# Attention scores: the maximum as bias of the exponential, and six more C products on GpSimd

## The diff under test

The subtraction of the maximum on VectorE is dropped. VectorE now writes only the maximum of each 64 columns, with its sign turned, and ScalarE's exponential reads the scores from PSUM, 64 columns at a time, with that value as bias. The bank of the scores is therefore handed back by ScalarE. Six units (14, 15, 44, 48, 56, 60) are added to the C products of GpSimd, 27 of 64 instead of 21. On TensorE, U1 and U2 go one group earlier. Two entries of the step tables move by one.

```diff
-SHIFT_AT = (1, 14, 17, 20, 34, 36, 44, 46)
+SHIFT_AT = (1, 14, 17, 19, 34, 36, 44, 46)
-EXP_AT = (4, 16, 19, 22, 36, 39, 46, 48)
+EXP_AT = (4, 16, 19, 21, 36, 39, 46, 48)
 BEHIND = {
-    4: ("PV0", "T2", "U0"), 5: ("PV1", "U1", "T3", "PV2"), 6: ("U2", "PV3", "U3", "S4"), 7: ("XD", "S5", "T4"),
+    4: ("PV0", "T2", "U0", "U1"), 5: ("PV1", "T3", "PV2", "U2"), 6: ("PV3", "U3", "S4"), 7: ("XD", "S5", "T4"),
-POOL_C = (0, 1, 4, 8, 12, 16, 17, 18, 20, 21, 24, 25, 28, 29, 30, 32, 33, 34, 36, 40, 52)
+POOL_C = (0, 1, 4, 8, 12, 14, 15, 16, 17, 18, 20, 21, 24, 25, 28, 29, 30, 32, 33, 34, 36, 40, 44, 48, 52, 56, 60)
             def exp_pair(j, products, pr):
-                products.taken(act, f"S{pr}")
-                nc.scalar.activation(prob[:, pr % 2], prob[:, pr % 2], ACT.Exp).then_inc(p_ready, 1)
+                act.wait_ge(max_ready, j * PAIRS + (pr + 1))
+                if pr >= 2:
+                    products.ready(act, f"T{pr - 2}")
+                for a in range(2 * SUB):
+                    cols = slice(a * T, a * T + T)
+                    ins = nc.scalar.activation(prob[:, pr % 2, cols], products.bank(f"S{pr}")[:, cols], ACT.Exp, bias=smax[:, pr % 2, a:a + 1])
+                ins.then_inc(products.taken_sem(f"S{pr}"), 1)
-            def shift_scores(j, products, pr):
+            def largest_scores(j, products, pr):
                 products.ready(vec, f"S{pr}")
                 sc = products.bank(f"S{pr}").rearrange("p (a m) -> p a m", m=T)
-                link(v.tensor_reduce(smax[:, pr % 2], sc, AX_X, ALU.max))
                 if pr >= 2:
-                    products.ready(vec, f"T{pr - 2}")
-                v.tensor_tensor(prob[:, pr % 2].rearrange("p (a m) -> p a m", m=T), sc,
-                                smax[:, pr % 2].unsqueeze(2).broadcast_to([P, 2 * SUB, T]), ALU.subtract).then_inc(products.taken_sem(f"S{pr}"), 1)
+                    products.taken(vec, f"S{pr - 2}")
+                v.tensor_reduce(smax[:, pr % 2], sc, AX_X, ALU.max, negate=True).then_inc(max_ready, 1)
             def turn_probs(j, products, pr):
-                pe.wait_ge(p_ready, j * PAIRS + (pr + 1))
+                products.taken(pe, f"S{pr}")
```

More of the change, by code:

```diff
@@ L214, in build @@
         emptied = [sem("emptied0"), sem("emptied1"), sem("emptied2")]
-        p_ready = sem("p_ready")
+        max_ready = sem("max_ready")
         y_ready, o_ready = sem("y_ready"), sem("o_ready")
@@ L927, in attention_step @@
                 if k in SHIFT_AT:
-                    shift_scores(a, products, SHIFT_AT.index(k))
+                    largest_scores(a, products, SHIFT_AT.index(k))
                 for part in range(4):
@@ L1226 @@
 VEC_DONE = VEC_GATE + 8 + 8 + 4 + 4 + IC + 2
-VEC_AHEAD, VEC_ATTENTION, VEC_MIDDLE = 1, PAIRS + 4, 2 + IC * (TAPS - 2)
+VEC_AHEAD, VEC_ATTENTION, VEC_MIDDLE = 1, 4, 2 + IC * (TAPS - 2)
 def vec_steps_before(i):
```

## What the kernel has to compute

```python
# layer 0
xn = layer_norm(x);  q, k, v = projections of xn, 16 heads of 16
att = softmax(einsum('bnhl,bmhl->bnmh', q, k) + mask, over m)
y = einsum('bnmh,bmhl->bnhl', att, v)
x = x + silu(layer_norm(y) * (1 + scale) + shift) @ out_w + out_b
# layer 1
u = silu(causal_conv(xn @ in_w_x, 4 taps));  z = xn @ in_w_z
dt, B, C = from u;  A = -exp(A_log)
for t: h = h * exp(dt_t * A) + (dt_t * u_t) * B_t;  y_t = sum over states of h * C_t
out = x + gate * ((y + u * D) * silu(z)) @ out_w
```

## Baseline

| | before |
|---|---|
| median of three runs | 2683.12 us (2679.89 to 2683.15) |
| the profiled execution, its time | 2682.18 us |
| the profiled execution, its span | 2680.4 us |
| TensorE busy | 2009.4 us (75%) |
| VectorE (DVE) busy | 2408.1 us (90%) |
| ScalarE (ACT) busy | 1620.0 us (60%) |
| GpSimd (POOL) busy | 2169.2 us (81%) |
| mean granted TensorE clock | 0.825 of full speed |

### Its profile

One profiled execution on the slowest core, in us unless ns is written; L12 is line 12 of the kernel. 1 busy time (PEld: TensorE's weight loads), 2 busy tenths in 40 slices (PEclk: granted clock), 3 DMA queues, 4 the chain that ended last, 5 costly groups with the idle time before them and its releaser, 6 DMA issues.

```text
span 2680.4 us, 38362 instructions
## 1 busy us (share of the span) xinstructions
PE 2009.4 (75%) x10696; PEld 926.5 (35%) x10696; DVE 2408.1 (90%) x3309; ACT 1620.0 (60%) x2901; POOL 2169.2 (81%) x1524
## 2 busy tenths in 40 slices
PE   5788787788778778777878788787787778766544
PEld 3444343343423334343333434233243423322111
DVE  1458999999999999999999998999999999999987
ACT  2457666756666665666666566666656666665532
POOL 0018988888898888888888888888888888889997
PEclk9798788888878888787987978888888988868665
DMA  3033234433333443333344333334434233434330
GB/s 127 27 90 81 63 75 103 103 84 89 86 72 79 102 103 79 95 80 72 86 102 103 78 95 72 79 87 102 103 71 102 65 85 79 103 95 94 94 86 8
DMA packets 166905, 227.86 MB, mean 85 GB/s; under 512 B 31089, under 2 KB 83217, under 8 KB 166738
## 3 DMA queue, kind: packets, MB, share of 16 engines
q1 hardware_dynamic: 163186, 222.43, 34.7%
q10 hardware_dynamic: 3552, 3.84, 0.4%
HBM read 175.24 MB, written 50.99 MB: 84 GB/s over the span
## 4 chain that ended last, share of the span: by engine, by line
POOL 40%; issue 23%; DVE 18%; PE 12%; ACT 5%; DMA 1%; POOLq 0%; DVEq 0%; SPq 0%; ACTq 0%
POOL bu L446 29%; DVE hp L895 10%; POOL hp L454 9%; DVE hp L904 4%; PE front L1029 4%; PE acc L1138 2%; PE front L1057 1%; POOL xt L435 1%; PE front L1061 1%; ACT z L517 1%; PE front L1123 1%; POOL gate L467 1%; ACT da L628 1%; DVE pre L868 1%; PE yb L1149 1%
## 5 line engine op out<-in xcount | busy, mean ns | idle before, releaser
L446 POOL TENSOR_TENSOR bu<-rep,b_rep 128x512 f32<-128x512 f32 x1024 | 1568.8, 1544 | 312.1 <-DVE hp L895 240.7
L895 DVE TENSOR_TENSOR_SCAN hp<-da,bu 128x512 f32<-128x512 f32 x1024 | 1232.2, 1211 | 89.9 <-ACT da L628 58.0
L628 ACT ACTIVATE da<-rep,a_col 128x504 f32<-128x504 f32 x1024 | 702.2, 689 | 434.1 <-DVE hp L895 431.1
L1138 PE MATMUL acc<-hp,sel_red 128*32 128x512 f32 x2048 | 360.8, 785 | 331.3 <-DVE hp L904 298.8
L904 DVE TENSOR_TENSOR hp<-hp,c_rep 128x512 f32<-128x512 f32 x688 | 546.6, 796 | 0.0
L454 POOL TENSOR_TENSOR hp<-hp,c_rep 128x512 f32<-128x512 f32 x336 | 442.2, 1316 | 0.0
L1029 PE MATMUL front<-xm,w_in 128*128 128x512 f32 x512 | 316.6, 752 | 45.2 <-ACT stage L529 26.9
L1138 PEld LDWEIGHTS acc<-hp,sel_red 128*32 128x32 f32 x2048 | 45.1, 120 | 518.9 <-issue 263.9
L1029 PEld LDWEIGHTS front<-xm,w_in 128*128 128x128 f32 x512 | 107.0, 231 | 213.2 <-issue 116.2
L435 POOL TENSOR_TENSOR xt<-xt,out_b_all 128x256 f32<-128x256 f32 x64 | 47.8, 751 | 154.3 <-DMA xt<-in_x 120.0
L1057 PE MATMUL front<-mask_bias,sel_b 128*128 128x512 f32 x256 | 164.5, 730 | 2.9 <-DVE da L788 2.0
(11 more groups left out here) (110 smaller groups left out, 2876.3 us busy)
## 6 DMA issues: line engine op xcount, KB each, us to landing
rep<-staged SPq DMA_DIRECT2D x512, 256.0 KB, 6.3
staged<-stage SPq DMA_DIRECT2D x64, 512.0 KB, 5.2
xz<-in_x SPq DMA_DIRECT2D x16, 512.0 KB
xt<-in_x SPq DMA_DIRECT2D x16, 512.0 KB, 8.2
gate<-gate_rows SPq DMA_DIRECT2D x32, 256.0 KB, 3.9
x_rows<-xt SPq DMA_DIRECT2D x16, 512.0 KB, 4.7
x_keep<-x_rows SPq DMA_DIRECT2D x16, 512.0 KB, 4.4
out_x<-gate SPq DMA_DIRECT2D x16, 512.0 KB, 3.2
```

Of the source, the lines that this page charges most:

```text
L446: nc.gpsimd.tensor_tensor(bu[:, k % BU_RING], rep4[:, c % 2, 1, q], b_rep[:, g], ALU.mult).then_inc(bu_ready, 1)
L628: nc.scalar.activation(seqs(da[k % 2][:])[:, :, 1:T], seqs(rep4[:, c % 2, 0, q])[:, :, 1:T], ACT.Exp, scale=a_col[:, u:u + 1]).then_inc(da ...
L895: v.tensor_tensor_scan(hp[:, k % HP_RING], da[k % 2][:], bu[:, k % BU_RING], 0.0, ALU.mult, ALU.add).then_inc(scanned, 1)
L1138: ins = t.matmul(acc[SD * q:SD * q + SD], sel_red[:], hp[:, (n * QD + q) % HP_RING], start=False, stop=(n % NG == NG - 1), tile_position=( ...
```

## Expected

VectorE, 95% busy, was taken to bound the kernel; after its relief GpSimd, at about 92%, would allow some 3.5%. Somewhat over a third, about 35 us, was counted on: 2648 us, range 2595 to 2705 us.

## Measured

Run time went up by 2.4%.

| | before | after |
|---|---|---|
| median | 2683.14 us (2679.89 to 2683.88, 4 runs) | 2748.54 us (2747.44 to 2749.57, 4 runs) |
| ratio | | 1.0244, 95% interval 1.0232 to 1.0256 |
| the profiled execution, its time and span | 2682.18 us, 2680.4 us | 2748.79 us, 2747.0 us |
| VectorE busy | 2408.1 us | 2325.2 us |
| GpSimd busy | 2169.2 us | 2264.1 us |

A forecast was written before the change was run, and what follows sets the result against it.

The forecast's parts named there:

- VectorE bounds the kernel, and 165 us come off it: Steady part: VectorE, 95% busy, is fullest; dropping 128 subtractions (88.6 us) and 96 C products (76 us) takes 165 us off.
- GpSimd gets 126 us more and becomes the fullest engine: 96 C products at 1316 ns add 126 us, lifting GpSimd from 87% to about 92%, above VectorE at about 89%.
- The forecast's 3.5%: Time would fall to 92/95, to about 2590 us, if GpSimd could be packed as tightly as VectorE is now.
- ScalarE gets 242 us more: Eight exponentials of 64 columns replace one of 512, adding 1.9 us to each of 128 pairs; ScalarE reaches about 73%.
- The late decays fall in steps 16 to 21, where three pairs stand among table loads: ScalarE has little room in these steps, so the decays there come later and hold up the scan.
- In steps 40 to 63 GpSimd becomes the limit, and VectorE's gain is only partly used: In these late scan steps of a tile GpSimd limits, so VectorE's relief counts only partly; no separate size given.
- The banks come free later, behind ScalarE: PSUM banks of the scores are released later, behind ScalarE; no size was given.
- The strongest way to a slower time, 2715 us: Steps 16 to 21: three pairs' 5.7 us appear whole as late decays, GpSimd returns the rest: 2 us more per tile.
- U1 and U2 are worth little: Placing these two TensorE products ahead of the sums should be worth little; no size was given.

## Afterwards

### Why the prediction was wrong

The prediction was 2648 us, 35 us faster, with a range to 2705; measured was 2748.54, 65 us slower. **The main cause** is the hand-back of the scores' PSUM bank. VectorE used to release it right after its subtraction. Now ScalarE releases it at the end of eight exponentials, which for the first and the sixth of the eight pairs stand in its order three scan steps behind the maximum. TensorE's next product in the bank of these two (`B3`, a product for the scan's B, and `DT1`, one for its step size) is one that ScalarE itself is to read soon after; it waits for it with the decays of the scan behind. TensorE waited for these two banks for 87.5 and 63.1 us in the whole run, where it had waited about 4 and 0 us. Of the 64 scan steps of a tile, steps 2 to 8 took 15.95 us in place of 11.65, and 36 to 44 took 20.25 in place of 16.10, on the mean of twelve tiles. With only these two exponentials called two steps earlier, and the same work, the kernel took 2674.23 us. With the kernel before, its subtraction and single exponential kept, and the bank handed back by ScalarE (two step-table entries moved as in the change), it took 2726.67 us against 2682.63.

Step by step:

- *VectorE bounds the kernel, and 165 us come off it.* That VectorE's relief brings time fits the run with the moved C products (2653.05 us, next point); but the relief was half as large. VectorE's busy time fell by 83 us. The subtraction went (88.6 us), but the C products fell only from 546.6 to 532.0 us where 76 had been counted: 96 fewer of them, and the mean of those that stayed rose to 901 ns from 796 for all before. These two rows make 103 us; records of neighbouring instructions overlap by about 0.08 us, so 224 fewer of them bring some 18 us less of busy time than their sum, by estimate.
- *GpSimd gets 126 us more and becomes the fullest engine.* The C products rose by 132.9 us, about as forecast, but GpSimd's busy share of the steady stretch rose only to 89%, because its `bu` products took 29 us less and the longer tile left it waiting. It did not make the loss: with the 27 C products and the order of U1 and U2 alone, the kernel took 2653.05 us, 30 us faster than before. So the part of the change that moves C products, with that order, was worth nearly what the whole was forecast to bring, and the new softmax cost 95 us on top of it. (The forecast's 3.5% was rough: 92/95 gives 3.2%, the unrounded shares 3.7%.)
- *ScalarE gets 242 us more.* It got 141 us (busy 1620.0 to 1761.1). The eight exponentials follow one another at 0.2 us, 1.73 us together; the modulation from which they were priced took 2.52 us, with a scale of its own besides the bias.
- *The late decays fall in steps 16 to 21, where three pairs stand among table loads.* The effect was there and small: in steps 14 to 24 the scan waited for decays for 2.2 us in each tile, before for 0.8, and not 5.7 us more. VectorE's relief covered it, and these steps became 0.79 us shorter. The loss was in steps 2 to 8 and 36 to 44, which the prediction did not look at.
- *In steps 40 to 63 GpSimd becomes the limit, and VectorE's gain is only partly used.* In steps 48 to 62 none of it was: they took 29.4 us before and 29.5 after, with GpSimd's busy share up from 83% to 97%. But VectorE stayed full as well, as the products that it kept became longer (told in the last section).
- *The banks come free later, behind ScalarE.* This was named and given no price, and here the prediction failed: it is the source of the two hold-ups above, 8.45 us per tile together, of which 4.7 came with the hand-back moved alone. Which product takes each bank next could have been read from the order of the products on TensorE: three places behind the scores of the sixth pair stands `DT1`, whose reader is called at step 40, one step after the exponential at 39. That order does not tell the price by itself: the bank of the fourth and of the eighth pair also goes to a product outside the softmax that ScalarE reads, and TensorE had waited for these two before as well (43.4 and 49.2 us, after the change 28.9 and 57.5).
- *The strongest way to a slower time, 2715 us,* had late decays as its mechanism, which is what the scan waited for (169.8 us, before 58.0), but from another wait and with less than its size.
- *U1 and U2 are worth little*: steps 24 to 36 changed by 0.25 us with the new order, the 27 C products and the old softmax; the order was not run alone.

The size of the exponential had a share of its own. One exponential of 512 columns, which leaves out the maxima of all but the first 64 columns and so computes something else, brought the kernel to 2665.73 us when used for all pairs, and to 2691.91 for the first and sixth pair alone; so 57 of those 83 us belong to the two pairs whose banks are newly waited for. The earlier call and the single exponential together gave 2624.64 us, 124 us less than the change as made, where the two gains by themselves make 157: they mostly add. In the two stretches they share: with the earlier call the single exponential brought 0.8 and 0.9 us per tile there, without it 1.0 and 2.0. In steps 14 to 24 it took the scan's wait for decays back to the 0.8 us of before. Why the filling of the pipeline gains so much by it is left open.

ScalarE's order explains why a wait of one engine spreads. The Trainium skill, page "PSUM — Partial Sum Buffer", section "Engine vs sequencer instructions", says that the queues of ScalarE, VectorE and GpSimd are strictly first in, first out. The trace agrees: while the softplus waited 1.50 us for `DT1`, the decay behind it did not start, though the scan that frees its bank had ended at 1442.9, and the scan waited 1.50 us too. The page "Perfetto Trace Analysis" of the Trainium skill, section "Matmuls", advises to rotate independent groups of matmuls through different banks, so that emptying one overlaps the matmuls of the next. For `DT0` and `DT1` the three banks in turn did this as long as each was emptied soon: they ran as one block of 1.98 us before, and TensorE stood idle for 4.25 us between them after.

### What to carry to other kernels

Moving the last read of a PSUM bank to another engine moves the hand-back to that engine's place in its own order; list which product takes each bank next, who reads that and whether it waited already, before counting busy time. If the new holder of the bank is also the reader of the next product, put its release well ahead of that read: here two entries of a step table were worth 74 us. An engine's relief can be lost whole when a small wait falls on the queue that feeds it. Count also what moved work does to the work that stays: here it made VectorE's remaining C products longer.

### What the runs showed of the hardware

Eight exponentials of 64 columns from PSUM with an own bias took 1.73 us in a row, though each lasted 325 ns on the mean: they overlap, and one more costs about 0.2 us. One of 512 columns from PSUM took 679 ns on the mean.

VectorE's C products of one shape took 652 to 1791 ns before and 653 to 1794 ns after, at a median of 667 and 668, so the higher mean comes from more long ones, not from slower ones: 142 of 688 took over 0.8 us before, 229 of 592 after. The Trainium skill, page "SBUF — State Buffer", section "SBUF: two separate sides", says that a VectorE operation with two SBUF inputs and a GpSimd operation that reads SBUF exclude each other at a shared pair of ports. The trace agrees: each of these 142 and 229 long products began while a GpSimd instruction was running, and ended 0.54 to 0.55 us after that one's end. No run here took GpSimd's reads away, so this rests on the ends alone. It eats up what moving products brings: in steps 48 to 62 the three that were moved had taken 2.1 us of VectorE in each tile, and the ten that stayed became 2.0 us longer together, which the sum of busy times had not allowed for.
